# Post-norm sequence model on one core: every loop of the engines' programs written out, with constants in place of loop registers

## The diff under test

All fourteen hardware loops become Python loops that write out each turn. With them every `i` is a constant: waits are for constants, DRAM addresses are constants, and conditions such as `isinstance(i, int)`, which kept apart the written-out turns, become conditions on the number. In a few places this changes work at an edge: the causal stage's SyncE stream leaves out its loads beyond the last sequence by `i + 1 < N`. The arithmetic and its order on each engine stay as they are.

```diff
@@ linear attention
-            with eng.Fori(0, N - 1) as i:
-                turn(i, lambda s, *kinds: front(i + 1, s, *kinds))
-            turn(N - 1, lambda s, *kinds: None)
+            for i in range(N):
+                if i + 1 < N:
+                    turn(i, lambda s, *kinds: front(i + 1, s, *kinds))
+                else:
+                    turn(i, lambda s, *kinds: None)
@@ linear attention, SyncE
-            with sp.Fori(0, N - 2) as i:
-                turn(i, True, True)
-            turn(N - 2, True, False)
-            turn(N - 1, False, False)
+            for i in range(N):
+                turn(i, i + 1 < N, i + 2 < N)
@@ causal attention
-            with eng.Fori(0, N - 1) as i:
+            for i in range(N):
                 for half in range(2):
-                    half_turn(i, half, True)
-            half_turn(N - 1, 0, True)
-            half_turn(N - 1, 1, False)
+                    half_turn(i, half, (i, half) != (N - 1, 1))
@@ causal attention, SyncE
-                if not isinstance(i, int):
+                if i + 1 < N:
@@ causal attention, GpSimd
-            with pool.Fori(0, N - 1) as i:
-                turn(i, True)
-            turn(N - 1, False)
+            for i in range(N):
+                turn(i, i + 1 < N)
@@ position attention
-            turn(0, 0, False, True)
-            turn(1, 1, True, True)
-            with eng.Fori(1, NT // 2 - 1) as i:
-                for parity in range(2):
-                    turn(i * 2 + parity, parity, True, True)
-            turn(NT - 2, 0, True, True)
-            turn(NT - 1, 1, True, False)
+            for j in range(NT):
+                turn(j, j % 2, j > 0, j + 1 < NT)
@@ slot rows, TensorE, GpSimd and VectorE alike
-            with pe.Fori(0, PAIRS) as i:
+            for i in range(PAIRS):
@@ experts, SyncE
-            with sp.Fori(0, TURNS - 1) as i:
-                turn(i, False)
-            turn(TURNS - 1, True)
+            for i in range(TURNS):
+                turn(i, i == TURNS - 1)
@@ experts, GpSimd
-            with pool.Fori(1, TURNS) as i:
+            for i in range(1, TURNS):
@@ experts, TensorE and VectorE alike
-            turn(0, True, False)
-            with pe.Fori(1, TURNS - 1) as i:
-                turn(i, False, False)
-            turn(TURNS - 1, False, True)
+            for i in range(TURNS):
+                turn(i, i == 0, i == TURNS - 1)
@@ experts, ScalarE
-            with act.Fori(0, TURNS) as i:
+            for i in range(TURNS):
@@ final norm
-            with eng.Fori(0, N // 2) as i:
+            for i in range(N // 2):
```

More of the change, by code:

```diff
@@ L1392, in turn @@
                     sp.dma_start(x_back[:], at_positions(x3, j)).then_inc(xb_in.sem, 16)
-                if has_front and not (isinstance(j, int) and j == NT - 2):
+                if has_front and j != NT - 2:
                     load_front(j + 2)
@@ L1509, in norm_front @@
             def norm_front(j):
-                if not (isinstance(j, int) and j == 0):
+                if j:
                     act.wait_ge(t1_ready.sem, t1_ready.at(j, -1))
@@ L1528, in front_pairs @@
                         act.wait_ge(q_ready.sem, q_ready.at(j, s))
-                        if s == 0 and not (isinstance(j, int) and j < 2):
+                        if s == 0 and j >= 2:
                             act.wait_ge(ao_done.sem, ao_done.at(j - 2, N - 1))
@@ L1978, in _ @@
             pool.wait_ge(loaded.sem, loaded.at(0, 7))
-            with pool.Fori(0, PAIRS) as i:
+            for i in range(PAIRS):
                 pool.tensor_copy(ends[:].rearrange("p (o k) -> p o k", o=1), bounds_all[:, bass.ds(i, 1), 1:2])
@@ L2020, in find @@
                 dve.drain()
-            with dve.Fori(0, PAIRS) as i:
+            for i in range(PAIRS):
                 dve.tensor_copy(rank[:, 0:1, :], rank_all[:, bass.ds(i, 1), :])
@@ L2154, in gather @@
                 pool.wait_ge(t_copied.sem, t_copied.at(i, 2 * u - 3))
-                if not (isinstance(i, int) and i == 0 and u < RING):
+                if (i or u >= RING):
                     v = u - RING
@@ L2173, in add @@
                 pool.wait_ge(o_copied.sem, o_copied.at(i, 2 * u + 1))
-                if u % BLOCKS == 0 and not (isinstance(i, int) and i * UNITS + u == 0):
+                if u % BLOCKS == 0 and i + u:
                     for v in (u - 1, u - 2):
@@ L2309, in split_w1 @@
                 dve.wait_ge(w1_in.sem, w1_in.at(i, e))
-                if not (isinstance(i, int) and i == 0 and e == 0):
+                if i or e:
                     dve.wait_ge(h_ready.sem, h_ready.at(i, e * BLOCKS * FC - 1))
@@ L2322, in copy_out @@
                     dve.wait_ge(o_ready.sem, o_ready.at(i, 2 * u + pair))
-                    if pair == 0 and not (isinstance(i, int) and i == 0 and u < 2):
+                    if pair == 0 and (i or u >= 2):
                         dve.wait_ge(added[u % 2].sem, added[u % 2].at(i, (u // 2) * A - 1))
```

## The program it belongs to

```python
def reference(x, ...):                                     # x [8, 1024, 256]
    x = layernorm(x + linear_attention(x))                 # elu+1 maps, KV and K sums over 1024 positions, gelu
    x = layernorm(x + real(ifft(fft(x) @ w)) + bias)       # one 256x256 matrix once w is turned into it
    x = layernorm(x + causal_attention(x, W_kqv, m))       # 16 heads of 16, score/16 + m*(k - q), softmax
    x = layernorm(x + position_attention_and_moe(x))       # attention over the batch axis, 8 experts, top 2,
    return x                                               # capacity 2560, ffn 1024, exact gelu

def causal_attention(x, W_kqv, m):
    k, q, v = jnp.split(x @ W_kqv, 3, axis=-1)             # [8, 1024, 16, 16] each
    score = jnp.einsum('bqhd,bkhd->bhqk', q, k) / 16 + m * rel
    score = jnp.where(causal, score, -jnp.inf)
    return jnp.einsum('bhqk,bkhd->bqhd', jax.nn.softmax(score), v)
```

## The kernel as it stood

| | before |
|---|---|
| time, median of 3 runs | 3604.3 us (3603.96 to 3607.34) |
| span of the profiled execution | 3604.2 us |
| instructions in it | 57389 |
| TensorE matmul busy | 2944.4 us (82%) |
| VectorE busy | 2552.6 us (71%) |
| ScalarE busy | 1368.7 us (38%) |
| GpSimd busy | 1288.4 us (36%) |
| DMA queue of instruction code, q8 | 147 packets, 2.41 MB |
| DMA queue of instruction code, q14 | 94 packets, 0.77 MB |

### One profiled run, no edit

The page is one execution under the profiler, slowest core; times in us unless marked ns, Lnnn a source line. Parts: engine busy times, 40 slices in busy tenths (PEclk is TensorE's granted clock), DMA queues, the critical chain, the costliest instruction groups (busy, mean ns, idle before and its releaser), DMA issues. The chain is left out here.

```text
span 3604.2 us, 57389 instructions
## 1 busy us (share of the span) xinstructions
PE 2944.4 (82%) x17796; PEld 1913.7 (53%) x17796; DVE 2552.6 (71%) x5175; ACT 1368.7 (38%) x2086; POOL 1288.4 (36%) x1288
## 2 busy tenths in 40 slices
PE   5888787589999999999965777544699999999990
PEld 3444444334444444444423455333699998999980
DVE  4788888587777777777825999957666666666642
ACT  2544444236555556555553444320122112212213
POOL 0232223201120220220215878813455555555532
PEclk8999999879999999999987777655899999999995
DMA  2222233443444344434311212120333343333325
GB/s 80 94 95 103 102 107 111 138 82 58 91 84 67 76 85 75 79 63 88 73 36 33 94 58 84 59 75 22 91 66 60 57 69 66 60 57 69 48 27 189
DMA packets 211081, 276.68 MB, mean 77 GB/s; under 512 B 38873, under 2 KB 170586, under 8 KB 207416
## 3 DMA queue, kind: packets, MB, share of 16 engines
q1 hardware_dynamic: 169624, 214.11, 23.6%
q0 software_dynamic: 32896, 51.01, 8.6%
q10 hardware_dynamic: 8320, 8.39, 0.7%
HBM read 164.04 MB, written 109.40 MB: 76 GB/s over the span
## 5 line engine op out<-in xcount | busy, mean ns | idle before, releaser
L1034 DVE TENSOR_REDUCE b_cmax<-b_ring 128x1 f32<-128x512 f32 (+3 forms) x1536 | 770.4, 552 | 206.7 <-PE b_ring L901 139.4
L1013 ACT ACTIVATE b_pt<-b_s 128x1024 f32<-128x1024 f32 (+3 forms) x768 | 602.4, 810 | 404.6 <-PE b_s L936 294.5
L901 PE MATMUL b_ring<-b_aug_k,b_aug_q 108*128 108x512 bf16 (+3 forms) x1536 | 516.9, 345 | 59.3 <-DVE b_aug_k L1120 26.4
L933 PE MATMUL b_s<-b_aug_q,b_aug_k 111*128 111x512 bf16 (+3 forms) x1536 | 501.1, 336 | 23.5 <-issue 19.7
L2265 ACT ACTIVATE e_hid<-e_h 128x512 f32<-128x512 f32 x320 | 191.4, 599 | 683.4 <-PE e_h L2221 648.9
L2180 POOL DMA_INDIRECT d_rows_all<-e_out,e_row x160 | 283.1, 1769 | 275.0 <-DVE e_out L2327 238.4
L2235 PE MATMUL e_o<-e_w_high,e_hid_high 128*128 128x256 f32 x1280 | 362.4, 283 | 0.0
L2235 PE MATMUL e_o<-e_w_low,e_hid_high 128*128 128x256 f32 x1280 | 361.9, 283 | 0.0
L2235 PE MATMUL e_o<-e_w_high,e_hid_low 128*128 128x256 f32 x1280 | 359.3, 281 | 0.0
L1155 POOL TENSOR_TENSOR b_h<-b_xs,b_att 128x256 f32<-128x256 f32 x64 | 46.6, 728 | 800.3 <-DVEq L1060 794.3
L951 PE MATMUL b_av<-b_pt,b_v 128*32 128x512 f32 (+3 forms) x3072 | 332.1, 505 | 0.0
(11 more groups left out here) (239 smaller groups left out, 5716.0 us busy)
## 6 DMA issues: line engine op xcount, KB each, us to landing
d_split<-a_parts SPq DMA_DIRECT2D x64, 384.0 KB, 2.6
b_aug_q<-d_split SPq DMA_DIRECT2D x192, 128.0 KB, 4.5
b_aug_k<-d_split SPq DMA_DIRECT2D x192, 128.0 KB, 6.8
d_v<-a_vs SPq DMA_DIRECT2D x8, 2048.0 KB, 6.5
b_v<-d_v SPq DMA_DIRECT2D x16, 1024.0 KB, 5.1
e_w_full<-in_w SPq DMA_DIRECT2D x16, 1024.0 KB, 5.6
a_xt<-in_xT SPq DMA_DIRECT2D x8, 1024.0 KB, 7.1
a_xs<-in_x SPq DMA_DIRECT2D x8, 1024.0 KB, 5.7
```

Source lines behind the costliest of these rows:

```text
L901: mm = pe.matmul(bank[:, 0:n_keys], q[0:SCORE_ROWS, hd, t * P:t * P + P], k[0:SCORE_ROWS, hd, 512 * kc:512 * kc + n_keys], start=True, sto ...
L933: mm = pe.matmul(bank[:, hh, 0:n], aug["k"][half][0:ROWS, hd, j * P:j * P + P], aug["q"][half][0:ROWS, hd, lo:lo + n], start=True, stop=no ...
L1013: act.activation(pt[:, k % 3, 2 * pair:2 * pair + 2, 0:n], s_bank[pair][:, :, 0:n], ACT.Exp).then_inc(exp_done.sem, 1)
L1034: dve.tensor_reduce(cmax[:, g, hd % G, t, kc:kc + 1], ring_bank[at % 3][:, 0:n_keys], AX.X, ALU.max).then_inc(ring_read.sem, 1)
```

## Measured

Faster: a run takes 1.7% less time than it did.

| | before | after |
|---|---|---|
| time, median (4 runs each) | 3605.8 us (3604.0 to 3610.9) | 3545.0 us (3542.3 to 3547.8) |
| ratio after/before | | 0.9833, 95% interval 0.9819 to 0.9847 |
| span of the profiled execution | 3604.2 us | 3540.5 us |
| instructions in it | 57389 | 49706 |
| linear stage: last store of its residual rows issued at | 680.5 us | 678.4 us |

The kernel is 60.8 us faster, 1.7%. The traces differ by 63.7 us, and 43.0 of these lie in six turns of causal attention. The linear stage gave next to nothing. Behind the last load of position attention, matmuls of the same number in both traces move 6.0 us further apart at one place in the experts, where TensorE's loop jumps back; the other 6.3 us are small steps in routing, slot rows and the final norm.

The account below looks back on a forecast made before the run. TensorE was taken to bound causal attention and the experts, VectorE the linear stage; 20 + 3 + 10 + 3 + 3 = 39 us off 3604, some given back, made 3568 us, range 3535 to 3595.

Parts of the forecast that it names:

- TensorE's six gaps of 3.3 us lie on the bounding engine, so all of them should go: 20 us.: Causal attention: six long TensorE gaps, taken as loop jump and code fetch, should all go, 20 us.
- VectorE's late maxima may be partly the same jump; I count 3 us.: Causal attention: TensorE's 14.7 us wait for VectorE's maxima may be partly the same jump; 3 us counted.
- The linear stage hides up to 20 us of jumps; I count 13.: Linear stage: six jumps may hide in waits for ScalarE, 10 us counted, plus 3 us of register work.
- In the experts nothing is gained.: Experts: at most 3.25 of 700 us are idle on TensorE, so no gain there.
- The remaining loops: The remaining short loops were given 3 us of gain.
- Some will be given back by the next limit: Whole kernel: part of the 39 us summed would be lost to the next limit, hence 3568 us.
- Straight code stalls as often as a jump did: Both long stages: two more 3.3 us fetch stalls per turn, about 3690 us; slower by over 0.2% given 0.07.

## Looking back

### Why the prediction was right in direction and range, and wrong about the engine

The forecast was 3568 us, 1.0% faster, in a range of 3535 to 3595; the median is 3545.0 us, 1.7% faster.

**Main cause.** In causal attention, VectorE's loop made it stop for 3.9 to 4.2 us behind each of six branches, late in the turn. TensorE, which bounds this stage, then waited for the maxima that VectorE takes of the scores (`b_cmax`), and it ran at a granted clock of 1.2 GHz for longer behind each turn end. With VectorE's causal loop alone written out, six turns of the causal stage took 817.9 us in place of 846.6; with it alone kept in the kernel after, they took 839.5 in place of 803.6. The change as a whole gave 43.0 us in these turns; the profiled executions differ by 63.7 us, the medians by 60.8.

**"TensorE's six gaps of 3.3 us lie on the bounding engine, so all of them should go: 20 us."** This step failed: the gain was put on the wrong engine. The gaps did go, but they were not the last thing that TensorE waited for. With TensorE's causal loop alone written out the kernel took 3603.3 us, with no difference to be measured, and TensorE's wait for the maxima grew from 14.7 to 42.3 us. With TensorE's two long loops kept in the kernel after, the six turns cost 6.9 us more.

**"VectorE's late maxima may be partly the same jump; I count 3 us."** This term was mis-sized by ten times: with VectorE's causal loop alone written out the six turns lost 28.7 us. The list of waits before had it in one line. Here it is for VectorE, 740 to 1700 us:

```profile
DVE b_cmax L1034 <- issue: 39.6, 72, 4.2
```

The longest wait is 4.2 us, no engine is named for it, and it is on an engine that is not the busiest. At the turn end in the kernel before, TensorE showed two idle stretches, and only the first had been counted in full:

```profile
907.99 0.61 PE L933 MATMUL b_s<-b_aug_q,b_aug_k 111*128 111x512 bf16 x1 [3.43 <-issue]
913.01 0.61 PE L901 MATMUL b_ring<-b_aug_k,b_aug_q 108*128 108x512 bf16 x1 [1.75 <-DVE b_cmax L1034]
```

**A gap was priced by its length, and the clock was not in the sum.** In the six turns the trace records 62.3 us at 1.2 GHz before and 27.3 after. The Trainium skill, TensorE: Matmul & The Clock Gate, section What's actually happening, says that idle time takes TensorE from 2.4 back to 1.2 GHz; the trace agrees (0.50 granted right behind the gap of 3.43 us, 1.00 again 12 us later). How much of the gain is clock can be bounded by the time between the same two matmuls, six turns apart. These are the windows between them in the kernel before, in the kernel after, and in the kernel after with VectorE's causal loop kept (length, then busy time and count of PE, PEld, DVE, ACT and POOL, then the clock):

```profile
900.10:1740.13 840.03, 791.66 (x6312) 354.51 (x6304) 634.88 (x1380) 476.85 (x626) 141.90 (x217) 0.96 0.42 78
895.23:1692.29 797.06, 774.66 (x6311) 351.68 (x6304) 636.80 (x1380) 473.07 (x620) 141.85 (x217) 0.99 0.45 82
904.49:1737.46 832.97, 776.37 (x6312) 352.94 (x6304) 636.75 (x1380) 473.06 (x620) 141.93 (x217) 0.96 0.43 78
```

Of the 43.0 us between the first two, 26.0 are idle time of TensorE (48.4 against 22.4 us) and 17.0 are the same matmuls taking less busy time; for TensorE's own matmuls the clock can account for these 17.0 at most. In the third kernel TensorE's busy time is only 1.7 us above that of the second, and 34.2 of its 35.9 us more are idle time: the half clock fell there where TensorE mostly waited. So waiting is the larger part and a slower TensorE the smaller one. What the half clock adds to the waits themselves was not separated. A pause of 3.9 us put on TensorE alone cost 1.7 us, because at that place it waits for VectorE in any case.

**"The linear stage hides up to 20 us of jumps; I count 13."** It gave 2.1 us by its last store, less than the same stage varies from run to run: in four traces with its loops this store was issued at 680.5 to 686.2 us, in four without them at 678.4 to 687.0. The branch rows of that loop before:

```profile
L236 PEldq COMPARE_BRANCH  x7: 83/215/239, 158.5 to 629.2; - x7
L236 DVEq COMPARE_BRANCH  x7: 54/67/72, 164.8 to 635.6; - x7
```

No engine stopped here; VectorE's next record came 0.23 to 0.27 us behind the branch. The waits of up to 4.9 us were real waits for ScalarE, and they are still there.

**"In the experts nothing is gained."** They gave 6.0 us. The 3.25 us of idle time, which the prediction took as a bound, were themselves one jump; the other 2.8 us fit the half clock behind it, which no run changed alone. With TensorE's two long loops kept in the kernel after, the same matmuls lost 4.1 us there. The branch of TensorE's loop in the experts before:

```profile
L2250 PEldq COMPARE_BRANCH  x2: 76/2628/5181, 3014.9 to 3257.2; - x2
```

Windows of 4 us in the kernel before, the first over the end of that stop, the second where TensorE goes on, with the granted clock at 0.50:

```profile
3016.00:3020.00 4.00, 1.14 (x10) 0.94 (x8) 0.88 (x2) 0.00 (x0) 1.01 (x1) 0.89 0.34 100
3020.00:3024.00 4.00, 3.62 (x13) 3.23 (x14) 2.19 (x5) 0.00 (x0) 3.39 (x3) 0.50 0.59 68
```

**The remaining loops, counted at 3 us**, gave 4.5 us from the end of causal attention to the last load of position attention and 6.3 us in routing, slot rows and the final norm; what in them gave it was not taken apart. Some 7 us of the causal gain belong to the loops of ScalarE, GpSimd and SyncE: with TensorE's loop kept and all others of the causal stage written out, its six turns took 810.5 us, and with VectorE's alone written out 817.9.

**"Some will be given back by the next limit"** happened, and to TensorE's own jumps: with its causal loop kept in the kernel after, TensorE had 19.6 us of "issue" gaps and waited 2.2 us for the maxima; in the kernel after the gaps are gone and that wait is 16.5 us. The forecast had left 3 us for this. The total came out larger all the same, since VectorE's loop, the experts and the short loops gave more than they were counted for. Here errors offset each other: had the 13 us counted for the linear stage come as well, the kernel would have been at the lower end of the range, near 3535 us.

**"Straight code stalls as often as a jump did"**, the case for the other side, did not happen: the code fetched is the same 3.2 MB, and no "issue" gap over 0.5 us is left on VectorE from 740 to 1700 us.

### What to carry to other kernels

Look for the "issue" waits with a long maximum on every engine at a loop's end, not on the busiest one alone, and ask which of them ends last. When two stops overlap, taking the earlier one away moves nothing. A stop on TensorE can cost more than its length if its clock falls behind it (3.25 us of idle time went with a loss of 6.0 in the experts), and less where it would have waited anyway (1.7 us for a pause of 3.9 in causal attention). So before pricing a gap look at the granted clock in the windows after it, and at who waits next.

### What the runs showed of the hardware that was not expected

- Whether a jump back is dear goes by the length of the loop's body. Counted as records in the trace before: TensorE's bodies of 2449 (causal) and 3167 (experts) stopped it for 3.3 to 5.2 us, that of 462 (linear) for 0.2. VectorE's of 474 (causal) and 537 (experts) stopped it for 3.9 and 2.7 us, those of 214 and 253 (linear, position) for 0.23 to 0.27. ScalarE's and GpSimd's, at most 267, never took over 0.25 us. The Trainium skill, Runtime: NRT & Kernel Launch, section Instruction fetch mechanics, says that an engine holds 512 instructions, TensorE 2048, and that a branch to code outside the window held waits for its fetch. TensorE's loops agree, and so do VectorE's with 537, 253 and 214 records; only that with 474 stopped below the page's 512. Why was not tried.
- The long loops fetched their code again in each turn. With VectorE's causal loop alone written out, queue q14 went from 94 packets to 69, and with it alone kept in the kernel after from 105 to 131; with TensorE's causal loop alone written out, q8 went from 147 to 130. At the turn end at 904 us before, one packet of q8 falls into TensorE's stop and one of q14 into VectorE's, while from 897 to 903.5 us there is none. That the stop is the wait for this code is argued from these rows; no run changed the fetch alone.
- A stop shows in different places: on TensorE as a branch of 3.5 us, on VectorE as nothing at all behind a branch of 63 ns.
- VectorE's stop took 4.9 to 5.1 us in the kernel where it was the only loop kept, against 3.9 to 4.2 us before. Why was not tried.
